# Softmax division from PSUM, per-tile query scale, and a reordered state scan in a fused decoder layer

**Profile.** The page is one execution under the profiler, slowest core; times in us unless marked ns, Lnnn a source line. Parts: engine busy times, 40 slices in busy tenths (PEclk is TensorE's granted clock), DMA queues, the critical chain, the costliest instruction groups (busy, mean ns, idle before and its releaser), DMA issues.

```text
span 58.8 us, 1257 instructions; the slowest of 8 cores (57.9 to 58.8 us)
## 1 busy us (share of the span) xinstructions
PE 51.5 (88%) x446; PEld 41.3 (70%) x446; DVE 42.0 (71%) x117; ACT 28.6 (49%) x69; POOL 25.9 (44%) x41
## 2 busy tenths in 40 slices
PE   4997699899797989569899689999999999999930
PEld 1331587689686824258586159999999999999920
DVE  0816569999990699999986752499997966844850
ACT  0461343499995972799869864404214124043000
POOL 5605393067988019989970997970000000000000
PEclk9999999999999999999999999999999999999999
DMA  0777899999999810000000000000000000000002
GB/s 0 141 120 205 119 290 341 295 316 306 318 297 370 363 74 0 6 0 0 11 0 0 0 0 0 0 0 0 0 0 11 0 0 0 0 0 0 0 21 68
DMA packets 1896, 5.39 MB, mean 92 GB/s; under 512 B 355, under 2 KB 1123, under 8 KB 1763
## 3 DMA queue, kind: packets, MB, share of 16 engines
q1 hardware_dynamic: 1597, 5.05, 28.6%
q10 hardware_dynamic: 294, 0.28, 2.3%
HBM read 5.20 MB, written 0.13 MB: 91 GB/s over the span
## 4 chain that ended last, share of the span: by engine, by line
PE 50%; DVE 30%; DMA 6%; issue 4%; POOL 4%; ACT 1%; POOLq 0%
PE banks L761 23%; PE banks L822 14%; DMA x<-in_x 6%; PE banks L602 5%; DVE probs L955 5%; DVE smax L950 4%; DVE banks L893 4%; DVE state L901 2%; POOL prod L386 2%; DVE inv_wide L977 2%; POOL rstd L366 2%; DVE stats L835 2%; PE banks L563 1%; PE banks L700 1%; DVE mean_var L839 1%
## 5 line engine op out<-in xcount | busy, mean ns | idle before, releaser
L536 ACT ACTIVATE silu<-banks 128x512 f32<-128x512 f32 x9 | 5.4, 598 | 14.0 <-PE banks L761 14.0
L761 PE MATMUL banks<-x_hi,w_in_hi 128*128 128x256 f32 x36 | 10.9, 303 | 0.0
L761 PE MATMUL banks<-x_hi,w_in_lo 128*128 128x256 f32 x36 | 10.1, 281 | 0.0
L761 PE MATMUL banks<-x_lo,w_in_hi 128*128 128x256 f32 x36 | 10.0, 282 | 0.0
L1036 DVE TENSOR_TENSOR hid<-banks,silu 128x512 f32<-128x512 f32 (+1 forms) x10 | 6.3, 635 | 5.0 <-ACT silu L536 3.7
L822 PE MATMUL banks<-w,hid 128*128 128x128 f32 x72 | 9.4, 275 | 0.0
L822 PEld LDWEIGHTS banks<-w,hid 128*128 128x128 f32 x72 | 8.8, 191 | 0.0
L380 POOL TENSOR_TENSOR w_in_lo<-w_in,w_in_hi 128x512 fp32r<-128x512 f32 x6 | 7.5, 1271 | 0.3 <-ACT w_in_hi L477 0.3
L546 PE MATMUL banks<-const-float32-0.0,zero 128*128 128x512 bf16 x21 | 7.2, 474 | 0.3 <-DVE stats L835 0.3
L761 PEld LDWEIGHTS banks<-x_hi,w_in_hi 128*128 128x128 f32 x36 | 6.8, 189 | 0.1
L761 PEld LDWEIGHTS banks<-x_hi,w_in_lo 128*128 128x128 f32 x36 | 6.8, 189 | 0.0
(11 more groups left out here) (133 smaller groups left out, 94.7 us busy)
## 6 DMA issues: line engine op xcount, KB each, us to landing
w_in<-in_w_in SPq DMA_DIRECT2D x3, 768.0 KB, 9.8
w<-in_w SPq DMA_DIRECT2D x1, 1152.0 KB, 15.2
outp<-in_outp SPq DMA_DIRECT2D x1, 704.0 KB, 6.9
kv<-in_kv SPq DMA_DIRECT2D x1, 256.0 KB, 4.8
cross<-in_cross SPq DMA_DIRECT2D x1, 224.0 KB, 7.1
wqkv<-in_wqkv ACTq DMA_DIRECT2D x1, 192.0 KB, 5.0
x<-in_x SPq DMA_DIRECT2D x1, 128.0 KB, 3.3
out<-x SPq DMA_DIRECT2D x2, 64.0 KB, 1.6
```

What stands on the lines that cost most here:

```text
L536: act.activation(silu[:, e % 2], h1_bank[e % 2].rearrange("q (f n) -> q f n", f=FCH), ACT.Silu).then_inc(silu_done, 1)
L761: return mm(dst[:, TOK * f:TOK * f + TOK], w[:, e, which, 128 * f:128 * f + 128], x_part[:, :], start=start, stop=stop, skip_group_check=True)
```

**Starting point.**

| what | before |
|---|---|
| median of 3 runs | 60.73 us (60.62 to 61.12) |
| the profiled execution's own time | 60.74 us |
| its span, slowest of 8 cores | 58.8 us (57.9 to 58.8 us over the cores) |
| busy share: PE / PEld / DVE / ACT / POOL | 88% / 70% / 71% / 49% / 44% |
| chain that ended last, by engine | PE 50%, DVE 30%, DMA 6%, issue 4%, POOL 4%, ACT 1% |
| granted TensorE clock | 1.0 on every core (0.999 on one) |

**Reference program.**

```python
x = x + stp(_layernorm(x))                       # linear recurrence over 64 steps, 16 heads of 8
#   state = retention * state + Gamma * outer(v_t, k_t);  y_t = (W_static + state) @ q_t
x = x + xattn(_layernorm(x), ctx, ctx, mask)     # 16 heads of 8, RoPE, causal and padding mask
#   attn = softmax(scores);  out = (attn @ v) @ Wo.T + bo
x = x + ffn(_layernorm(x))                       # 1 shared and 8 routed experts of width 256, top 2
#   w = top-2 sigmoid gates over their sum; out = (shared + routed) / 3
```

**Patch.** Seven edits. (1) The recurrence scans both rows of pair 0 ahead of the next outer product. (2) The query scale is computed for each tile apart: VectorE makes variance plus epsilon (with the mask's term), GpSimd the power, and the exponents of a tile wait for their own scale. (3) ScalarE copies the spread inverse sums to SBUF instead of the raw values, and VectorE multiplies the values from PSUM by that copy. (4) ScalarE's copies for both tiles stand ahead of the high parts of experts 5 and 6, which stood between the two before. (5) TensorE spreads tile 1's inverse ahead of the residual and the last values. (6) GpSimd waits for the first widening ahead of its low part, does one low part there instead of two, and does that of expert 5 after the gate weights are ready. (7) Filler products on TensorE move: 1 instead of 3 between the scores, 3 instead of 1 ahead of the transposes.

```diff
-BUSY = dict(between_scores=3, before_turns=1, between_cross=1, at_stats=4,
+BUSY = dict(between_scores=1, before_turns=3, between_cross=1, at_stats=4,
...
-LOW_EARLY, LOW_MIDDLE, LOW_FOLDED, LOW_POOL = 1, 2, 4, 6
+LOW_EARLY, LOW_MIDDLE, LOW_FOLDED, LOW_NORM, LOW_POOL = 1, 2, 3, 5, 6
...
# GpSimd
-            pool.wait_ge(q_rot, NT)
-            pool.wait_ge(aggr_done[1], NT)
-            pool.tensor_scalar(eps_hd[:, :], mean_var[1][:, :, 1], EPS, float(HD), ALU.add, ALU.mult).then_inc(scale_step, 1)
...
-            pool.tensor_tensor(q_scale[:, :], var_eps[1][:, :], neg_half[:, :].broadcast_to([128, NT]), ALU.pow).then_inc(rstd_done[1], 1)
+            for t in range(NT):
+                pool.wait_ge(var_done[1], t + 1)
+                pool.tensor_tensor(q_scale[:, t:t + 1], var_eps[1][:, t:t + 1], neg_half[:, :], ALU.pow).then_inc(rstd_done[1], 1)
             low_weights(range(LOW_EARLY, LOW_MIDDLE))
...
+            pool.wait_ge(inv_widened, 1)
             low_weights(range(LOW_MIDDLE, LOW_FOLDED))
             for t in range(NT):
                 inv_std(2, t)
-            low_weights(range(LOW_FOLDED, LOW_POOL))
+            low_weights(range(LOW_FOLDED, LOW_NORM))
...
+            pool.wait_ge(weight_ready, 1)
+            low_weights(range(LOW_NORM, LOW_POOL))
# ScalarE
-                if n == 0:
-                    act.wait_ge(rstd_done[1], 1)
+                act.wait_ge(rstd_done[1], j + 1)
...
-            def raw_values(j):
-                act.wait_ge(av_mm, LAST_PIECE[j] + 1)
-                act.activation(y_raw[:, tile(j)], y_bank[j], ACT.Copy).then_inc(y_raw_done, 1)
+            def copy_inverse(j):
+                act.wait_ge(inv_spread, j + 1)
+                act.activation(inv_of_value[:, tile(j)], inv_bank[j], ACT.Copy).then_inc(inv_copied, 1)
...
-            raw_values(0)
+            copy_inverse(0)
+            copy_inverse(1)
             high_weights(range(HIGH_MIDDLE, HIGH_LATE))
-            raw_values(1)
# TensorE
+            pe.wait_ge(q_rot, NT)
+            keep_busy(BUSY["between_scores"], bank[5])
+            for g in range(2):
+                score_bias_under(GROUPS + g)
             pe.wait_ge(stat_done[1], NT)
-            keep_busy(BUSY["between_scores"], bank[7])
-            pe.wait_ge(q_rot, NT)
-            for g in range(GROUPS):
+            for g in range(2, GROUPS):
                 score_bias_under(GROUPS + g)
...
             values(3)
+            spread_inv(1)
+            cross_residual(1)
             values(4)
-            cross_residual(1)
-            spread_inv(1)
             cross_out(0)
# VectorE
             scan(0)
+            scan(1)
             hebbian(2)
-            scan(1)
+            scan(2)
             hebbian(3)
-            scan(2)
+            scan(3)
+            scan(4)
             hebbian(4)
-            for n in range(3, len(SCANS)):
-                scan(n)
+            scan(5)
+            scan(6)
...
+            dve.tensor_scalar(poison_eps[:, :], poison[:, :], EPS * HD, None, ALU.add).then_inc(poison_eps_ready, 1)
...
+            def scale_var(t):
...
+                dve.tensor_scalar(var_eps[1][:, t:t + 1], mean_var[1][:, t, 1:2], float(HD), poison_eps[:, t:t + 1], ALU.mult, ALU.add).then_inc(var_done[1], 1)
+            norm_var(1, 0)
+            scale_var(0)
...
-            for n in range(NP):
+            row_max(0)
+            norm_var(1, 1)
+            shift(0)
+            scale_var(1)
+            for n in range(1, NP):
...
             def divide(j):
-                dve.wait_ge(inv_spread, j + 1)
-                dve.wait_ge(y_raw_done, j + 1)
-                dve.tensor_tensor(yT[:, tile(j)], inv_bank[j], y_raw[:, tile(j)], ALU.mult).then_inc(y_done, 1)
+                dve.wait_ge(inv_copied, j + 1)
+                dve.wait_ge(av_mm, LAST_PIECE[j] + 1)
+                dve.tensor_tensor(yT[:, tile(j)], y_bank[j], inv_of_value[:, tile(j)], ALU.mult).then_inc(y_done, 1)
```

More of the change, by code:

```diff
@@ L158, in build @@
         poison = sb("poison", [128, NT])
-        eps_hd = sb("eps_hd", [128, NT])
+        poison_eps = sb("poison_eps", [128, NT])
         smax = sb("smax", [128, NT, GROUPS, PER_GROUP])
@@ L167, in build @@
         inv_wide = sb("inv_wide", [128, NT, HEADS, HD])
-        y_raw = sb("y_raw", [128, TOK])
+        inv_of_value = sb("inv_of_value", [128, TOK])
         yT = sb("yT", [128, TOK])
@@ L272, in build @@
         poison_ready = sem("poison_ready")
-        scale_step = sem("scale_step")
+        poison_eps_ready = sem("poison_eps_ready")
         shifted = sem("shifted")
@@ L280, in build @@
         row_sum_done = sem("row_sum_done")
-        y_raw_done = sem("y_raw_done")
+        inv_copied = sem("inv_copied")
         inv_done = sem("inv_done")
@@ L296, in build @@
         gate_step = sem("gate_step")
+        weight_ready = sem("weight_ready")
         h1_mm = sem("h1_mm")
@@ L934, in _ @@
             dve.tensor_scalar(poison[:, :], masked_most[:, :], OVERFLOW, 0.0, ALU.mult, ALU.mult).then_inc(poison_ready, 1)
+            dve.wait_ge(poison_ready, 1)
+            dve.tensor_scalar(poison_eps[:, :], poison[:, :], EPS * HD, None, ALU.add).then_inc(poison_eps_ready, 1)
             for t in range(NT):
@@ L942, in _ @@
                 norm_stats(1, t)
-            for t in range(NT):
-                norm_var(1, t)
+            def scale_var(t):
+                dve.wait_ge(aggr_done[1], t + 1)
+                if t == 0:
+                    dve.wait_ge(poison_eps_ready, 1)
+                dve.tensor_scalar(var_eps[1][:, t:t + 1], mean_var[1][:, t, 1:2], float(HD), poison_eps[:, t:t + 1], ALU.mult, ALU.add).then_inc(var_done[1], 1)
+            norm_var(1, 0)
+            scale_var(0)
             def row_max(n):
@@ L1081, in _ @@
             dve.wait_ge(gate_step, n)
-            n = link(dve.scalar_tensor_tensor(weight.ap(), chosen.ap(), 1.0 / (SHARED + TOP_K),
-                                              inv_total[:, :].unsqueeze(2).broadcast_to([128, NT, EXPERTS]), ALU.mult, ALU.mult))
-            dve.wait_ge(gate_step, n)
+            dve.scalar_tensor_tensor(weight.ap(), chosen.ap(), 1.0 / (SHARED + TOP_K),
+                                     inv_total[:, :].unsqueeze(2).broadcast_to([128, NT, EXPERTS]), ALU.mult, ALU.mult).then_inc(weight_ready, 1)
+            dve.wait_ge(weight_ready, 1)
             add_expert(1)
```

**Effect.** Slower: a run takes 0.99% more time than it did.

The changed kernel is slower: its time is 1.0099 times that of before, with a 95% interval of 1.0066 to 1.0132, so about 61.35 us against 60.75 us. The median over all 20 of its runs is 62.16 us, because in about half of them one or more cores show a lower granted clock; the ratio leaves those runs out.

What follows compares the result with a forecast made beforehand. Short-instruction chains bind until 34.5 us, then TensorE's expert products, so x_hi's time counts. Recurrence's 0.3 us gain offsets ScalarE's 0.3 us delay; scale steps' 0.1 to 0.2 us is about returned by back-to-back x_hi: 60.6 us, range 60.0 to 61.3.

Steps and rivals of the forecast that it cites:

- The recurrence gives 0.3 us, since GpSimd's products start earlier.: Recurrence: scanning both rows of pair 0 together starts GpSimd's first two products about one outer product earlier, gaining about 0.3 us.
- VectorE's extra scale steps cost 0.1 to 0.2 us.: Query scale: the steps added on VectorE cost 0.1 to 0.2 us.
- The first widening stands until GpSimd's instruction is done; with GpSimd waiting it takes 0.1 to 0.2 us.: Division, first widening: 1.30 us before, seemingly held by GpSimd's low part; with GpSimd waiting it needs 0.1 to 0.2 us.
- The second widening ends about 0.5 us earlier.: Division, second widening: still meets one GpSimd low part, but ends about 0.5 us earlier than 30.51 us.
- The copy of tile 1's inverse ends at 30.5 us, and behind it ScalarE alone sets x_hi, 0.3 us late, which the recurrence gives back.: ScalarE before the experts: copy ends about 30.5 us, then 1.1 and 2.54 us put x_hi at about 34.1, 0.3 us later.
- The two x_hi that now follow back to back return about as much as the scale steps cost, 0.1 to 0.2 us.: Experts' input: the two x_hi, now back to back, return about what VectorE's scale steps cost, 0.1 to 0.2 us.
- Slower, if GpSimd's late folds or a lower clock hold x_hi back.: Slower case: late folds hold the second widening, or waiting lowers TensorE's clock; x_hi about 0.7 us late, 61.4 us; over 1% slower 0.24.

**Why the prediction was wrong.**

No change was forecast, 60.6 us in a range of 60.0 to 61.3 us; the kernel became slower by 0.7% to 1.3%, about 61.35 us.

The main cause is the order in TensorE's queue at the division of the attention's values by their softmax sums, with the order in ScalarE's queue behind it. The change put tile 1's spread (the product that turns its inverse sums) and a residual ahead of the last values, and ScalarE's high parts of two experts behind the copies of the inverse. In a kernel with the last two pieces of values in one group ahead of that spread and with the high parts ahead of both copies, all else as changed, the first expert product starts 0.53 us earlier than in the changed kernel (25.67 us after the first outer product instead of 26.20), and the time is 1.0016 (0.9971 to 1.0062) times that of before. With only the high parts moved it starts 0.15 us earlier (26.05), so TensorE's order is worth 0.38 us of the 0.53, the largest single part of the loss.

The reordered scans and the added scale steps on VectorE come second: with both put back the experts start 0.44 us earlier, 0.13 us of it with the scans alone. Against these stands GpSimd's wait for the first widening (the copy that spreads tile 0's inverse sums over each head's columns): with scans, scale and division all put back, so that the waits, the low parts they move and the fillers are what is left, the kernel is faster than before, 0.9938 (0.9902 to 0.9974), and the experts start 0.30 us earlier than before. Minus 0.30, plus 0.44, plus 0.53, and 0.08 for the form of the division make 0.75 of the 0.77 us.

- *The recurrence gives 0.3 us, since GpSimd's products start earlier.* This step failed. VectorE lost its interleaving: a scan right behind its own outer product starts 0.71 us after that product's start, one behind an unrelated product 0.59 us after it. The scans end 0.42 us later (7.28 to 7.70), GpSimd's last product waits for them, and with the scan order alone put back the experts start 0.13 us earlier. The prediction looked at when the first product could start; what counts is when the last one can.
- *VectorE's extra scale steps cost 0.1 to 0.2 us.* Right in kind, undersized: the two steps of 0.2 us stand in a chain that has no pause from the statistics to the last shift, and with the power that follows on GpSimd they cost 0.31 us by subtraction (0.44 less the 0.13 of the scans).
- *The first widening stands until GpSimd's instruction is done; with GpSimd waiting it takes 0.1 to 0.2 us.* The mechanism was right: 1.30 us before, 0.21 us where GpSimd's fold ends 0.04 us into it, 0.51 us in the changed kernel, where the late scale steps push GpSimd's last fold over it. The Trainium skill, "SBUF — State Buffer", section "Who interferes with whom", describes an exclusive lock on a pair of ports that VectorE's copies can share with GpSimd: whoever comes first keeps it for its whole instruction. The trace agrees: four copies that overlap a GpSimd instruction (the second before, both after, the second with all put back) end 0.08 us after it.
- *The second widening ends about 0.5 us earlier.* It ended 0.19 us earlier, counted from the first outer product, and 0.90 us earlier with scans, scale and division put back.
- *The copy of tile 1's inverse ends at 30.5 us, and behind it ScalarE alone sets x_hi, 0.3 us late, which the recurrence gives back.* (x_hi is the high part of the experts' input.) This step failed. The copy ended at 31.60 us, 0.8 us later than forecast once the 0.32 us are taken off by which the first outer product starts later in the profile after. And ScalarE's order alone was worth 0.15 us, shown by the kernel in which its high parts stand ahead of both copies. What the prediction left out is that the division also needs the values, and that TensorE takes its queue in order: the last values now stood behind tile 1's spread and a residual. VectorE sat idle for 1.24 us ahead of tile 1's division, the last 0.58 us of it for the values alone, as the inverse was there. The change of order was known, and the prediction gave it no price; it measured 0.38 us.
- *The two x_hi that now follow back to back return about as much as the scale steps cost, 0.1 to 0.2 us.* Right: the first x_hi starts 0.95 us later after the change (25.32 us against 24.37), the first expert product 0.77 us later.
- *Slower, if GpSimd's late folds or a lower clock hold x_hi back.* The time named there, 61.4 us, was met, by another way and so by luck: the second widening still ended earlier than before, and the granted clock was 1.0 on every core of the profile.

What TensorE's order costs is seen in its rows. From the first spread to the first output product it needs 2.19 us in the changed kernel and 1.78 us with the division as before, without a pause in either. The same 16 value products take 0.82 us in one group, and 0.56 us twice in two groups of 8 with spread and residual between, 0.30 us more. That is no fixed price of a product: in the same chain the 16 values of an earlier piece, of two groups of heads, took 0.57 us, as long as 8 of one group of heads. By the starts of single products in the trace, those of different groups of heads run side by side. In the group of 16 the second piece's products begin 0.25 us after the first piece's, while the last of the first piece begins at 0.42 us. Splitting the group loses this overlap, 0.16 of the 0.41 us. The other 0.24 us go to one more change between the two kinds of product: a value product starts 0.21 us behind a spread or a residual, and the second product after the values 0.21 us behind the first, where two such products in a row start 0.11 us apart. The Trainium skill, "TensorEngine Tiling (Array Packing)", section "Key Properties", says that a change of tiling mode drains TensorE. The values use 32 columns of the array and what stands around them all 128, and the trace agrees in that each change costs time; no run here parts that drain from other costs of a change.

Not tried: TensorE's order with ScalarE's left as changed, the scale steps alone, the fillers alone.

**What to carry to other kernels.**

Where an engine's queue has no pause, what moves its end is the work and the changes of shape in the queue, and a result that is ready earlier buys nothing if the last operand still stands behind other work; price every line that moves ahead of the last operand, and every group of products that is split (0.38 us at the experts here). Give an in-order engine unrelated work between a producer and its consumer (its lack cost 0.12 us at each of three places here), and judge a reorder that feeds another engine sooner by its last hand-over, not by its first. An edit that removes a wait (here, with the low parts and fillers it moves, 0.0062 of 60.75 us, 0.38 us) can be hidden in a bundle that is slower, so do the parts apart.

**What the runs showed of the hardware.**

- VectorE's small operations can stand behind GpSimd too: the step that makes the mask's term on 2 columns took 0.17 us before and 1.12 us after, where it overlaps a low part of GpSimd, and ended 0.03 us after it. It was off the path.

```profile
18.06 1.26 POOL L381 TENSOR_TENSOR w_in_lo<-w_in,w_in_hi 128x512 fp32r<-128x512 f32 x1 [0.21 <-ACT w_in_hi L476]
18.23 1.12 DVE L936 TENSOR_SCALAR poison<-masked_most 128x2 f32<-128x2 f32 x1
```

- Counted from the first outer product, the points agree over the cores to some 0.02 us (25.75 to 25.76 us for the experts' start on all eight cores with scans and scale put back, 25.42 to 25.44 us before the change), far finer than the times, whose intervals are 0.13 us and more to either side. That is what let differences of 0.13 us be read at all. It does not always hold: in the kernel with the high parts first and the last values in one group, two cores lie 0.19 and 0.27 us later from the first rotation on, so the median of the eight is taken.
